# Graph attention on one core: one value chunk instead of two ahead of the last graph's scores, its adjacency load ahead of the block moves, and ScalarE's moves issued in two runs

## The chip, the cores and the metric

The kernel runs on one NeuronCore of one Trainium2 chip. The metric is device time in microseconds (us). A kernel's time is the median of several runs; one further execution was taken with the hardware profiler, and all durations here come from that one.

## The reference

There are B = 32 independent graphs, each with 512 nodes of 512 features. For each graph x and its 0/1 adjacency matrix adj, in fp32:

```
Q, K, V = x @ Wq, x @ Wk, x @ Wv
sc  = (Q @ K^T) / sqrt(512)
sc  = where(adj == 0, -inf, sc);  rows that are masked throughout become 0
w   = softmax(sc)
y   = x + (w @ V) @ Wo + bo
out = layer_norm(y) * gamma + beta
```

## The kernel before

**Tiling.** P = 128 partitions; a 512 x 512 matrix is R = C = 4 chunks of 128 x 512. The weights are folded at the start into m_qk = Wq Wk^T and m_vo = Wv Wo, so a graph needs four matrix products: queries (x times m_qk), scores (queries times x), values (x times m_vo) and attention (probabilities times values). Each fp32 operand is kept as a high and a low part in the fp32r type, and a product is the sum of three: high by high, high by low, low by high. A chunk of a product is therefore 4 x 3 = 12 matmuls of 128x128 by 128x512 into one PSUM bank (`product`, lines 231 to 237, and `attend`, lines 256 to 263). The eight banks are used as `left` and `right`, four each.

**Who does what.** ScalarE makes the high parts (`high`, line 334) and the exponentials (line 341). VectorE makes the low parts by subtraction (`low`, line 450), turns the adjacency into an additive mask in place (line 458), masks the scores in PSUM and takes the row maxima (line 470), and transposes the probabilities in blocks of 32 x 32 (`turn`, line 475). The blocks still have to change partitions; this is done by 16 DMAs of 64 KB from `blocks` to `p_raw` (`move_blocks`, line 164), one for each pair of a 32-partition source and destination. From `p_raw` ScalarE and VectorE make the high and low parts of the transposed probabilities (`high_pt`, `low_pt`), which are the attention's left operand. GpSimd adds x and the bias ahead of the output (line 614) and does part of the layer norm.

**Order.** Every engine runs a list written out by hand, and semaphores join the lists. SP's queue holds the loads, the moves and the stores, in the order in which it issues them; a wait on SP holds everything behind it. The graphs run in a software pipeline in which TensorE does the scores of graph b, the queries and values of graph b + 1 and the attention of graph b. The last two graphs, B - 2 and B - 1, are written out (TensorE from line 314, ScalarE from line 413, VectorE from line 573, SP from line 215). There the values of graph B - 1 are divided into two runs of chunks, `early` and `late` (line 136): TensorE does the early chunks, then the scores of graph B - 1, then the late chunks, then the attention of graph B - 2 into `left` and that of B - 1 into `right`. Attention chunk i of graph B - 2 needs the bank of value chunk i, so it waits for that chunk's low part.

The moves of the last graph are shared: SP issues eight (`sync_quadrants`), and ScalarE the other eight from its own queue (`scalar_quadrants`, lines 427 to 431), after the first late value chunk's eviction and before the second's. Both wait until all four chunks of the last graph's probabilities are turned (`turned`) and until the low parts of the graph before are made (`pt_lo`). `high_pt(..., last=True)` waits for all 16 moves; its result goes to the buffers of the queries, `q_t`.

**The end.** `end_output` (lines 564 to 571) does, on VectorE, for one chunk of 128 rows: the sum with the scaled attention product (line 499), its statistics (504), their aggregation (507), and the subtraction of the mean with the product by gamma (570). There are eight such chunks. GpSimd computes the reciprocal deviation from the aggregate (lines 646 and 648), ScalarE scales by it (440), GpSimd adds beta (652), and SP stores the chunk (225); for the last two chunks VectorE does the scaling and the beta itself (line 600). In VectorE's list the four `low_pt` of the last graph stand in two pairs, the first pair after output chunk 0 and the second after chunk 1 (lines 584 to 592).

Of the kernel before, what the change touches and what calls it, by code (L numbers as in the profile page):

```python
# [17 lines left out]
def graph_attention(nc, xT, x, adj, wqT, wkT, wvT, wo, bo, gamma, beta, out):  # L18
    B, L, D = x.shape
    C = D // P  # L20
    R = L // P
# [10 lines left out]
    with ExitStack() as ctx:  # L32
# [6 lines left out]
        def split_pair(name):  # L39
            return sb(name + "_hi", [P, C, D], F32R), sb(name + "_lo", [P, C, D], F32R)  # L40
# [4 lines left out]
        q_t = split_pair("q_t")  # L45
        v = [split_pair(f"v{k}") for k in range(2)]
        p_t = split_pair("p_t")
# [85 lines left out]
        w_part = [v[0], v[1], p_t, q_t]  # L133

        left, right = banks[:4], banks[4:]
        early, late = range(C - 2), range(C - 2, C)
        WARM = 10


        sync_quadrants, scalar_quadrants = range(S // 2), range(S // 2, S)  # L140
# [6 lines left out]
        @block.sync  # L147
        def _(sp):
            def load_xt(b):
                sp.dma_start(x_t_raw[:], xT[b]).then_inc(xt_loaded, 16)  # L150

            def load_adj(b):
                sp.dma_start(adj_raw[:], adj_rows[b]).then_inc(adj_loaded, 16)

            def load_x(b, par):
                sp.dma_start(y[par][:], x_rows[b]).then_inc(x_loaded, 16)

            def move_blocks(b, first=False, quadrants=range(S)):
                sp.wait_ge(turned, STEPS * b + STEPS)
                if not first:  # L160
                    sp.wait_ge(pt_lo, STEPS * b)
                for s in quadrants:
                    for t in range(S):
                        sp.dma_start(p_raw[Q * s:Q * s + Q, t], blocks[Q * t:Q * t + Q, s]).then_inc(moved, 16)

            def next_adj(b):
                sp.wait_ge(masked, STEPS * b + STEPS)
                load_adj(b + 1)

            def next_xt(b):  # L170
                sp.wait_ge(xt_lo, STEPS * b + 3 * STEPS)
                load_xt(b + 3)

            def store_and_load(b, par):
                sp.wait_ge(out_ready, STEPS * b)
                sp.dma_start(out_rows[b - 1], y[1 - par][:]).then_inc(stored, 16)
                sp.wait_ge(stored, 16 * b)
                load_x(b + 1, 1 - par)

            def graph(b, par):  # L180
                move_blocks(b)
                next_adj(b)
                next_xt(b)
                store_and_load(b, par)

            for k in range(2 * C):
                for w in (2 * (k // C), 2 * (k // C) + 1):
                    c = k % C
                    if k == 0 and w == 1:
                        continue  # L190
                    sp.dma_start(w_raw[w][:, c, :], w_src[w][P * c:P * c + P, :]).then_inc(w_loaded[k], 16)
            load_xt(0)
            for row, tile in ((gamma, gamma_bc), (beta, beta_bc), (bo, bo_bc)):
                sp.dma_start(tile[:], row.rearrange("(a d) -> a d", a=1).broadcast_to([P, D])).then_inc(ln_loaded, 16)
            load_adj(0)
            sp.wait_ge(xt_lo, STEPS)
            load_xt(1)
            load_x(0, 0)
            sp.wait_ge(w_lo, 4 * C)
            sp.wait_ge(x_loaded, 16)  # L200
            load_x(1, 1)
            sp.wait_ge(xt_lo, 2 * STEPS)
            load_xt(2)
            move_blocks(0, first=True)
            next_adj(0)
            next_xt(0)
            with sp.Fori(1, B - 5, 2) as b:
                graph(b, 1)
                graph(b + 1, 0)
            graph(B - 5, 1)  # L210
            graph(B - 4, 0)
            move_blocks(B - 3)
            next_adj(B - 3)
            store_and_load(B - 3, 1)
            move_blocks(B - 2)
            next_adj(B - 2)
            store_and_load(B - 2, 0)
            move_blocks(B - 1, quadrants=sync_quadrants)
            for g in range(2):
                for i in range(R):  # L220
                    if g == 0 or i < R - by_vector:
                        sp.wait_ge(end_out, R * g + i + 1)
                    else:
                        sp.wait_ge(end_chunk_out, i - (R - by_vector) + 1)
                    sp.dma_start(out_rows[B - 2 + g][:, i, :], y[g][:, i, :]).then_inc(end_stored, 16)
            sp.wait_ge(stored, 16 * (B - 2))
            sp.wait_ge(end_stored, 32 * R)
# [104 lines left out]
        def _(act):  # L332
            def high(dst, src, signal):
                act.activation(dst, src, ACT.Copy).then_inc(signal, 1)  # L334
# [4 lines left out]
            def exponential(b, par, i, half):  # L339
                act.wait_ge(masked, STEPS * b + i + 1)  # L340
                act.activation(probs[:, i, :], half[i][:], ACT.Exp, bias=neg_max[:, par, i:i + 1],  # L341
                               scale=-1.0, accum_out=row_sum[:, par, i:i + 1]).then_inc(exp_done, 1)
# [11 lines left out]
            def high_v(b, par, m, half):  # L354
                act.wait_ge(v_ps, STEPS * b + m + 1)
                high(v[par][0][:, m, :], half[m][:], v_hi)

            def high_pt(b, i, p_pair, last=False):
                if last:
                    act.wait_ge(moved, MOVES * b + END_MOVES)  # L360
                    act.wait_ge(moved_scalar, END_MOVES)
                else:
                    act.wait_ge(moved, MOVES * b + MOVES)
                high(p_pair[0][:, i, :].rearrange("p (k s j) -> p s k j", k=R, s=S), p_raw[:, :, i, :, :], pt_hi)
# [52 lines left out]
            exponential(B - 2, 0, 3, left)  # L417
            for e in range(C):
                high_q(B - 1, e, right)
            for i in range(R):  # L420
                high_pt(B - 2, i, p_t)
            for m in early:
                high_v(B - 1, 1, m, left)
            for i in range(R):
                exponential(B - 1, 1, i, right)
            high_v(B - 1, 1, late[0], left)
            act.wait_ge(turned, STEPS * B)
            act.wait_ge(pt_lo, STEPS * (B - 1))
            for s in scalar_quadrants:
                for t in range(S):  # L430
                    act.dma_start(p_raw[Q * s:Q * s + Q, t], blocks[Q * t:Q * t + Q, s]).then_inc(moved_scalar, 16)  # L431
            for m in late[1:]:
                high_v(B - 1, 1, m, left)
            for i in range(R):
                high_pt(B - 1, i, q_t, last=True)
# [12 lines left out]
        def _(dve):  # L448
# [33 lines left out]
            def low_v(b, par, m, half):  # L482
                dve.wait_ge(v_hi, STEPS * b + m + 1)
                low(v[par][1][:, m, :], half[m][:], v[par][0][:, m, :], v_lo)

            def low_pt(b, i, p_pair):
                dve.wait_ge(pt_hi, STEPS * b + i + 1)
                split = [t[:, i, :].rearrange("p (k s j) -> p s k j", k=R, s=S) for t in p_pair]
                low(split[1], p_raw[:, :, i, :, :], split[0], pt_lo)
# [64 lines left out]
            def all_masked(b, par, half):  # L554
                mask_scores(b, par, 0, half)
                mask_scores(b, par, 1, half)
                turn(b, 0)
                mask_scores(b, par, 2, half)
                turn(b, 1)
                mask_scores(b, par, 3, half)  # L560
                turn(b, 2)
                turn(b, 3)

            def end_output(g, i, half):
                b = B - 2 + g
                chunk = y[g][:, i, :]
                output(b, g, i, half)
                moments(b, g, i)
                dve.wait_ge(moments_ready, STEPS * b + i + 1)
                dve.scalar_tensor_tensor(chunk, chunk, mean_var[:, g, i, 0:1], gamma_bc[:],  # L570
                                         ALU.subtract, ALU.mult).then_inc(end_scaled, 1)

            all_masked(B - 2, 0, left)
            for e in range(C):
                low_q(B - 1, e, right)
            for i in range(R):
                low_pt(B - 2, i, p_t)
            additive_mask(B - 1)
            for m in early:
                low_v(B - 1, 1, m, left)  # L580
            all_masked(B - 1, 1, right)
            for m in late:
                low_v(B - 1, 1, m, left)
            inverse_sums(B - 2, 0)
            end_output(0, 0, left)
            low_pt(B - 1, 0, q_t)
            low_pt(B - 1, 1, q_t)
            end_output(0, 1, left)
            low_pt(B - 1, 2, q_t)
            low_pt(B - 1, 3, q_t)  # L590
            end_output(0, 2, left)
            end_output(0, 3, left)
            inverse_sums(B - 1, 1)
            for i in range(R):
                end_output(1, i, right)
# [91 lines left out]
```

## Time and profile before

| | |
|---|---|
| median of 3 runs | 1432.54 us (1432.52 to 1434.24) |
| the profiled execution's own time | 1432.64 us |
| its span, first to last instruction | 1430.8 us |
| TensorE busy | 1419.1 us, 99% of the span |
| VectorE busy | 842.5 us, 59% |
| ScalarE busy | 485.6 us, 34% |
| GpSimd busy | 553.3 us, 39% |
| TensorE's mean granted clock | 0.998 of full speed |

The profiled execution's time is longer than its span by what lies before the first and behind the last instruction, 1.84 us. A matmul row in the timeline has a duration of 0.39 us, but matmuls overlap, so TensorE's pace is read from the starts of successive rows. Times in the rows are microseconds from the start of the span. A bracket at the end of a row tells how long the engine was idle before it and what released it. DMA issues are rows of the issuing engine's queue (SPq, ACTq), and their duration is that of issuing, not of the transfer.

### The profile page before, as it was taken

What the parts mean: (1) busy time and instruction counts of PE and PEld (TensorE: products, weight loads), DVE (VectorE), ACT (ScalarE), POOL (GpSimd) and SP (SyncE); (2) the same over time, 40 slices, a digit from 0 to 9 for tenths busy, and PEclk for the clock granted to TensorE, in tenths of its full rate; (3) what the DMA queues carried; (4) which work ended last, traced back from release to release, by engine and by line L of the source; (5) the groups of instructions that cost most, each with busy time, mean ns of one, the idle gap of its engine ahead of it and who ended that gap; (6) DMA issues with size and microseconds to landing.
All of it is one profiled execution on the core that took longest, in us unless ns stands there. A gap on an engine that the chain in (4) does not pass through costs nothing.

```text
span 1430.8 us, 17643 instructions
## 1 busy us (share of the span) xinstructions
PE 1419.1 (99%) x6250; PEld 1174.2 (82%) x6250; DVE 842.5 (59%) x1635; ACT 485.6 (34%) x919; POOL 553.3 (39%) x517
## 2 busy tenths in 40 slices
PE   9999999999999999999999999999999999999997
PEld 7888888888888888888888888888888888888886
DVE  5455655656556556556566556565565565665647
ACT  4332343332433323433323333234333234333232
POOL 1113344423344323444233444233443334442325
PEclk9999999999999999999999999999999999999999
DMA  7124432344432344323344323444323443234332
GB/s 286 49 70 148 147 108 72 124 136 147 130 93 94 125 145 147 117 83 108 131 147 146 95 81 124 139 147 119 97 97 126 147 147 115 70 121 134 118 118 89
DMA packets 82721, 173.02 MB, mean 121 GB/s; under 512 B 10640, under 2 KB 10640, under 8 KB 78608
## 3 DMA queue, kind: packets, MB, share of 16 engines
q1 hardware_dynamic: 82176, 172.01, 37.5%
q10 hardware_dynamic: 528, 0.79, 0.2%
q8 instruction: 10, 0.16, 0.0%
q14 instruction: 7, 0.06, 0.0%
HBM read 105.64 MB, written 33.55 MB: 97 GB/s over the span
## 4 chain that ended last, share of the span: by engine, by line
PE 97%; DVE 1%; ACTq 0%; DMA 0%; issue 0%; ACT 0%; DVEq 0%
PE bank L235 24%; PE bank L236 24%; PE bank L234 24%; PE bank L261 8%; PE bank L262 8%; PE bank L260 8%; PE bank L276 1%; PE bank L280 1%; PE bank L281 1%; DVE y L499 0%; DVE stats L504 0%; ACTq L431 0%; DVE y L570 0%; DMA blocks<-in_wkT 0%; DVE q_t_lo L450 0%
## 5 line engine op out<-in xcount | busy, mean ns | idle before, releaser
L614 POOL TENSOR_TENSOR y<-y,bo_bc 128x512 f32<-128x512 f32 x128 | 162.0, 1297 | 677.6 <-DMA y<-in_x 677.6
L341 ACT ACTIVATE probs<-bank,neg_max 128x512 f32<-128x512 f32 x128 | 87.6, 684 | 525.1 <-DVE neg_max L470 525.1
L628 POOL TENSOR_TENSOR y<-y,gamma_bc 128x512 f32<-128x512 f32 x120 | 151.6, 1296 | 123.0 <-ACT y L347 123.0
L234 PE MATMUL bank<-x_t_hi,m_qk_hi 128*128 128x512 f32 x512 | 199.2, 389 | 0.0
L235 PE MATMUL bank<-x_t_lo,m_qk_hi 128*128 128x512 f32 x512 | 199.2, 389 | 0.0
L236 PE MATMUL bank<-x_t_hi,m_qk_lo 128*128 128x512 f32 x512 | 199.2, 389 | 0.0
L234 PE MATMUL bank<-m_vo_hi,x_t_hi 128*128 128x512 f32 x512 | 199.2, 389 | 0.0
L235 PE MATMUL bank<-m_vo_lo,x_t_hi 128*128 128x512 f32 x512 | 199.2, 389 | 0.0
L236 PE MATMUL bank<-m_vo_hi,x_t_lo 128*128 128x512 f32 x512 | 199.2, 389 | 0.0
L234 PE MATMUL bank<-x_t_hi,q_t_hi 128*128 128x512 f32 x512 | 199.2, 389 | 0.0
L235 PE MATMUL bank<-x_t_lo,q_t_hi 128*128 128x512 f32 x512 | 199.2, 389 | 0.0
L236 PE MATMUL bank<-x_t_hi,q_t_lo 128*128 128x512 f32 x512 | 199.2, 389 | 0.0
L260 PE MATMUL bank<-v_hi,p_t_hi 128*128 128x512 f32 x496 | 192.9, 389 | 0.0
L261 PE MATMUL bank<-v_lo,p_t_hi 128*128 128x512 f32 x496 | 192.9, 389 | 0.0
L262 PE MATMUL bank<-v_hi,p_t_lo 128*128 128x512 f32 x496 | 192.9, 389 | 0.0
L470 DVE CUSTOM_DVE_ANT_0 bank<-bank,adj_raw 128x512 f32<-128x512 f32 x128 | 89.0, 696 | 163.5 <-issue 163.5
L631 POOL TENSOR_TENSOR y<-y,beta_bc 128x512 f32<-128x512 f32 x120 | 177.3, 1508 | 0.0
L450 DVE TENSOR_TENSOR x_t_lo<-x_t_raw,x_t_hi 128x512 fp32r<-128x512 f32 x128 | 156.4, 1224 | 0.0
L450 DVE TENSOR_TENSOR v_lo<-bank,v_hi 128x512 fp32r<-128x512 f32 x128 | 88.2, 690 | 113.9 <-ACT v_hi L334 113.8
L499 DVE SCALAR_TENSOR_TENSOR y<-bank,row_inv,y 128x512 f32<-128x512 f32 x128 | 96.0, 750 | 97.3 <-PE bank L262 97.2
L450 DVE TENSOR_TENSOR q_t_lo<-bank,q_t_hi 128x512 fp32r<-128x512 f32 x128 | 88.1, 688 | 87.6 <-ACT q_t_hi L334 87.6
L334 ACT ACTIVATE q_t_hi<-bank 128x512 fp32r<-128x512 f32 x128 | 76.6, 598 | 178.8 <-PE bank L236 178.8
(76 smaller groups left out, 2056.4 us busy)
## 6 DMA issues: line engine op xcount, KB each, us to landing
x_t_raw<-in_xT SPq DMA_DIRECT2D x32, 1024.0 KB, 8.4
adj_raw<-in_adj SPq DMA_DIRECT2D x32, 1024.0 KB, 5.6
y<-in_x SPq DMA_DIRECT2D x32, 1024.0 KB, 5.0
p_raw<-blocks SPq DMA_DIRECT2D x504, 64.0 KB, 2.0
out_y<-y SPq DMA_DIRECT2D x30, 1024.0 KB, 10.4
out_y<-y SPq DMA_DIRECT2D x8, 256.0 KB, 2.0
probs<-in_wqT SPq DMA_DIRECT2D x4, 256.0 KB, 4.1
p_raw<-in_wvT SPq DMA_DIRECT2D x4, 256.0 KB, 5.7
```

The costliest lines, as they stand in the source:

```text
L234: pe.matmul(bank[:], a_hi[:, c, a_cols], b_hi[:, c, :], start=(c == 0), stop=False)
L235: pe.matmul(bank[:], a_hi[:, c, a_cols], b_lo[:, c, :], start=False, stop=False)
L236: last = pe.matmul(bank[:], a_lo[:, c, a_cols], b_hi[:, c, :], start=False, stop=(c == C - 1))
L260: pe.matmul(half[i][:], p_hi[:, i, cols(j)], v_hi_part[:, j, :], start=(j == 0), stop=False)
L261: pe.matmul(half[i][:], p_hi[:, i, cols(j)], v_lo_part[:, j, :], start=False, stop=False)
L262: done = pe.matmul(half[i][:], p_lo[:, i, cols(j)], v_hi_part[:, j, :], start=False, stop=(j == R - 1))
L450: dve.tensor_tensor(dst, src, high_part.bitcast(F32), ALU.subtract).then_inc(signal, 1)
L470: dve.tensor_tensor_reduce(bank[:], bank[:], mask_add[:, i, :], -SCALE, 3.0e38, ALU.add, ALU.min, neg_max[:, par, i:i + 1]).then_inc(maske ...
L499: dve.scalar_tensor_tensor(y[par][:, i, :], half[i][:], row_inv[:, par, i:i + 1], y[par][:, i, :], ALU.mult, ALU.add).then_inc(y_ready, 1)
L614: pool.tensor_tensor(y[par][:, i, :], y[par][:, i, :], bo_bc[:], ALU.add).then_inc(resid_ready, 1)
L628: pool.tensor_tensor(y[par][:, i, :], y[par][:, i, :], gamma_bc[:], ALU.mult).then_inc(scaled, 1)
L631: pool.tensor_tensor(y[par][:, i, :], y[par][:, i, :], beta_bc[:], ALU.add).then_inc(out_ready, 1)
```

## The change

It touches four lists, at the last two graphs alone. (1) `early` becomes one value chunk and `late` three; TensorE's code is the same but runs over these ranges. (2) On SP, the load of the last graph's adjacency is issued ahead of the 16 moves of graph B - 2 instead of behind them. (3) On ScalarE, the early value chunk is evicted ahead of the high parts of graph B - 2's probabilities; ScalarE's eight moves of the last graph are issued as two runs of four, each followed by the eviction of a late value chunk, the third late chunk after both. (4) On VectorE, the additive mask of the last graph and the early value chunk come ahead of the low parts of graph B - 2's probabilities; the four low parts of the last graph's probabilities come ahead of all output chunks, where they stood in pairs after chunks 0 and 1.

```diff
-        early, late = range(C - 2), range(C - 2, C)
+
+        early, late = range(1), range(1, C)
...
+            next_adj(B - 2)
             move_blocks(B - 2)
-            next_adj(B - 2)
             store_and_load(B - 2, 0)
...
-            for i in range(R):
-                high_pt(B - 2, i, p_t)
             for m in early:
                 high_v(B - 1, 1, m, left)
             for i in range(R):
+                high_pt(B - 2, i, p_t)
+            for i in range(R):
                 exponential(B - 1, 1, i, right)
-            high_v(B - 1, 1, late[0], left)
             act.wait_ge(turned, STEPS * B)
             act.wait_ge(pt_lo, STEPS * (B - 1))
-            for s in scalar_quadrants:
+            for k, s in enumerate(scalar_quadrants):
                 for t in range(S):
                     act.dma_start(p_raw[Q * s:Q * s + Q, t], blocks[Q * t:Q * t + Q, s]).then_inc(moved_scalar, 16)
-            for m in late[1:]:
+                high_v(B - 1, 1, late[k], left)
+            for m in late[len(scalar_quadrants):]:
                 high_v(B - 1, 1, m, left)
...
-            for i in range(R):
-                low_pt(B - 2, i, p_t)
             additive_mask(B - 1)
             for m in early:
                 low_v(B - 1, 1, m, left)
+            for i in range(R):
+                low_pt(B - 2, i, p_t)
             all_masked(B - 1, 1, right)
             for m in late:
                 low_v(B - 1, 1, m, left)
             inverse_sums(B - 2, 0)
-            end_output(0, 0, left)
-            low_pt(B - 1, 0, q_t)
-            low_pt(B - 1, 1, q_t)
-            end_output(0, 1, left)
-            low_pt(B - 1, 2, q_t)
-            low_pt(B - 1, 3, q_t)
-            end_output(0, 2, left)
-            end_output(0, 3, left)
+            for i in range(R):
+                low_pt(B - 1, i, q_t)
+            for i in range(R):
+                end_output(0, i, left)
```

## Rows read from the trace of the kernel before

**Rows 1.** The page, part 1: busy us (share of the span) xinstructions, by engine
```profile
PE 1419.1 (99%) x6250; PEld 1174.2 (82%) x6250; DVE 842.5 (59%) x1635; ACT 485.6 (34%) x919; POOL 553.3 (39%) x517
```

**Rows 2.** Chain that ended last, in order of time: start us, us, engine, tile, line
```profile
1396.91 0.24 PE bank L236
...
1401.71 0.62 ACTq L431
1402.38 0.61 ACT v_hi L334
...
1403.82 0.76 DVE y L499
```

**Rows 3.** Timeline of TensorE, last graph: start us, us, engine, line, operation, out<-in
```profile
1383.38 0.39 PE L234 MATMUL bank<-x_t_hi,q_t_hi 128*128 128x512 f32 x1
...
1394.26 0.39 PE L234 MATMUL bank<-m_vo_hi,x_t_hi 128*128 128x512 f32 x1
...
1399.70 0.39 PE L260 MATMUL bank<-v_hi,p_t_hi 128*128 128x512 f32 x1
...
1421.23 0.39 PE L262 MATMUL bank<-v_hi,q_t_lo 128*128 128x512 f32 x1
```

**Rows 4.** Timeline of VectorE, last two graphs: [idle before <-releaser] at the end
```profile
1367.27 0.69 DVE L470 CUSTOM_DVE_ANT_0 bank<-bank,adj_raw 128x512 f32<-128x512 f32 x1 [1.40 <-issue]
...
1378.77 0.69 DVE L450 TENSOR_TENSOR q_t_lo<-bank,q_t_hi 128x512 fp32r<-128x512 f32 x1 [2.03 <-ACT q_t_hi L334]
1381.70 2.50 DVE L450 TENSOR_TENSOR p_t_lo<-p_raw,p_t_hi 128x512 fp32r<-128x512 f32 x4 [2.24 <-ACT p_t_hi L334]
1386.43 1.23 DVE L458 TENSOR_SCALAR adj_raw<-adj_raw 128x2048 f32<-128x2048 int32 x1 [2.23 <-DMA adj_raw<-in_adj]
...
1394.46 0.69 DVE L470 CUSTOM_DVE_ANT_0 bank<-bank,adj_raw 128x512 f32<-128x512 f32 x1 [1.40 <-issue]
...
1396.06 0.71 DVE L475 STREAM_TRANSPOSE blocks<-probs 128x512 f32<-128x512 f32 x1 [0.28 <-ACT probs L341]
...
1406.25 1.28 DVE L450 TENSOR_TENSOR q_t_lo<-p_raw,q_t_hi 128x512 fp32r<-128x512 f32 x2
1407.45 0.74 DVE L499 SCALAR_TENSOR_TENSOR y<-bank,row_inv,y 128x512 f32<-128x512 f32 x1
...
1409.88 2.38 DVE L450 TENSOR_TENSOR q_t_lo<-p_raw,q_t_hi 128x512 fp32r<-128x512 f32 x2
1412.18 0.74 DVE L499 SCALAR_TENSOR_TENSOR y<-bank,row_inv,y 128x512 f32<-128x512 f32 x1
...
1424.49 0.74 DVE L499 SCALAR_TENSOR_TENSOR y<-bank,row_inv,y 128x512 f32<-128x512 f32 x1
```

**Rows 5.** Timeline of ScalarE (ACTq: its DMA queue), last two graphs
```profile
1381.04 2.20 ACT L334 ACTIVATE p_t_hi<-p_raw 128x512 fp32r<-128x512 f32 x4 [2.30 <-DMA p_raw<-blocks]
...
1397.18 0.60 ACT L334 ACTIVATE v_hi<-bank 128x512 fp32r<-128x512 f32 x1 [1.15 <-PE bank L236]
1397.24 5.09 ACTq L431 DMA_DIRECT2D p_raw<-blocks  x8
...
1403.86 2.19 ACT L334 ACTIVATE q_t_hi<-p_raw 128x512 fp32r<-128x512 f32 x4 [0.88 <-DMA p_raw<-blocks]
```

**Rows 6.** Timeline of SP's DMA queue, last two graphs: us is the issuing of all xcount
```profile
1369.60 10.02 SPq L164 DMA_DIRECT2D p_raw<-blocks  x16
1379.66 0.58 SPq L153 DMA_DIRECT2D adj_raw<-in_adj  x1
1380.29 0.53 SPq L176 DMA_DIRECT2D out_y<-y  x1
1390.40 0.37 SPq L156 DMA_DIRECT2D y<-in_x  x1
1396.80 5.18 SPq L164 DMA_DIRECT2D p_raw<-blocks  x8
```

**Rows 7.** Timeline of GpSimd, last graph
```profile
1395.47 5.04 POOL L614 TENSOR_TENSOR y<-y,bo_bc 128x512 f32<-128x512 f32 x4 [21.25 <-DMA y<-in_x]
...
1410.35 1.36 POOL L652 TENSOR_TENSOR y<-y,beta_bc 128x512 f32<-128x512 f32 x1
```

## The prediction

> **What bounds the kernel now.** The page comes first, with busy time by engine [rows 1]: TensorE is busy for 1419.1 of 1430.8 us. So little done beside it can pay before it has ended; what can shrink is the stretch from its last matmul to the last store. The second view is the chain in order of time over the last graph [rows 2]: behind TensorE at 1396.91 it runs through ScalarE's queue, where eight DMA issues stand, then a value eviction at 1402.38, and from 1403.82 VectorE's outputs. The third is TensorE's timeline [rows 3]: the last graph's scores start at 1383.38, its two late value chunks at 1394.26, the attention products at 1399.70, and the last matmul at 1421.23. The scores' 48 matmuls take 10.88 us, the values' 24 take 5.44 and the 95 steps from the first attention matmul to the last take 21.53: 0.227 us apart in each, so without a gap, and a product of 12 takes 2.72 us. The fourth is VectorE's timeline [rows 4], beside ScalarE's [rows 5] and those of SP [rows 6] and GpSimd [rows 7].
>
> A reader of VectorE's timeline sees the backlog. The last output chunk's product ends at about 1421.46 (the last start plus 0.23), and VectorE follows a finished product by 0.20 us: the scores end at 1394.26 and the mask reads them at 1394.46. It could take that chunk at 1421.66; it takes it at 1424.49, **2.83 us late** [rows 3, 4]. Two things make the backlog: the first chunk is taken at 1403.82, and four low halves of the last probabilities stand between chunks, for 1407.45 - 1406.25 = 1.20 us and 1412.18 - 1409.88 = 2.30 us.
>
> The profiled execution took 1432.64 us, 1.84 more than its span and 0.10 above the median of 1432.54. A measurement of this kernel can tell about 0.2% from no change, which is 2.87 us.
>
> **TensorE's order.** The first value run has one chunk instead of two, so the scores start at 1383.38 - 2.72 = 1380.66 and end at 1391.54; the value chunks that follow are three instead of two and end at 1399.70 as before. The sum on TensorE is zero, if its waits are met. The scores need the last low half of the queries: 1378.77 + 0.69 = 1379.46, 1.2 us ahead [rows 4]. The first attention product needs only value chunk 0; chunks 1 to 3 are due 2.72 us apart, at 1402.42, 1405.14 and 1407.86, and by the steps below their low halves are done by 1398, 1400.7 and 1401.3.
>
> **Adjacency ahead of the moves.** SP's moves of the graph before the last begin at 1369.60, take 10.02 us to issue, and only then comes the adjacency at 1379.66, whose mask starts at 1386.43 [rows 4, 6]. Its wait, on the last masked scores, is met before the probabilities are turned, at 1367.27 + 0.69, so it is issued at about 1368; 6.8 us (1379.66 to 1386.43) put it at 1375. Its issue of under 0.6 us fits before the moves at 1369.6. The mask (1.23 us) then follows the query halves, 1379.46 to 1380.7. The price is that 16 moves share the queue with 1 MB. Lower bound: none, they land at 1381.04 as now. Upper bound: from 1375 they drain no faster than they are issued now, 10.0 us, and land 1.4 us later (1379.62 to 1381.04), so 1386.4. I take the lower: in the last graph two queues issue 16 moves in 5.5 us (1396.80 to 1402.33) and the last lands 1.5 us later [rows 5, 6], so the backlog of some eight moves can be caught up by 1381. What waits behind them, in order: the high and low halves (first low half 0.66 us after landing, 2.50 us in all), then three masks and two turns ahead of the last mask, 3 x 0.69 + 2 x 0.71 = 3.49 us. The last mask can't start before 1391.54 + 0.20 = 1391.74, so the moves may land as late as 1391.74 - 6.65 = 1385.1. The upper bound therefore costs 1.3 us in the turn. The Trainium skill's page DMA: Bandwidth & Descriptors, section Queues, rings and completion order, says that each engine consumes a queue's descriptors in ring order, which speaks against putting the load first. By that rule the first moves wait for the load; by the rows the last one is caught up, and both give the forecast unless the upper bound holds.
>
> The store of the graph before and the load of the last x follow the moves, so they start 0.6 us earlier; their 10.1 us (1380.29 to 1390.40) and 5.1 us (to 1395.47) are then upper bounds, since the adjacency no longer precedes the store. GpSimd's residual (5.04 us) ends by 1400 [rows 6, 7]. On VectorE and ScalarE one value chunk moves ahead of the probability halves: it is finished at 1380.66, evicted by 1381.5, and delays those halves by 0.5 us, inside the margin above.
>
> **The turn and the moves of the last graph.** From the last mask to the end of the last turn it now takes 1394.46 to 1396.77, 2.31 us [rows 4]. From 1391.74 that ends at 1394.05, 2.72 us earlier. SP's eight moves issue in 5.18 us, to 1399.26. ScalarE's eight take 5.09, or 0.636 each [rows 5]. They now come as four (to 1396.63), the eviction of chunk 1 (dispatched within 0.1 us, as at 1397.18), and four (to 1399.28). Chunk 2 is evicted at 1399.33, and chunk 3 at 1399.90, when its product is done. The last issue is followed by the first high half after 1403.86 - 1402.33 = 1.53 us: 1400.81. Splitting the run costs nothing beyond 0.1 us, as the moves' landing covers the evictions. Without that cover each 0.6 us eviction would go to the low halves.
>
> **VectorE's order.** The low half of chunk 3 is now followed by the first output 1.44 us after its eviction began (1402.38 to 1403.82); from 1399.90 that frees VectorE at 1401.34. The first low half of the probabilities follows its high half by 0.66 us (1381.04 to 1381.70): 1401.47. Four take 2.40 us at the 0.60 each of the pair from 1406.25 to 1407.45. So the first output is taken at 1403.87, as late as today, but with all four low halves done. Two output steps of 2.43 us (1403.82 to 1406.25) and the 12.31 us from the third output to the last (1412.18 to 1424.49) give 1421.04. This is 0.62 us before TensorE lets it go at 1421.66, so **TensorE becomes the bound**. Everything behind the last output, 1424.49 to the end, keeps its length.
>
> The low halves' other price is the 1.10 us by which the second pair exceeds the first: GpSimd's 1.36 us addition at 1410.35 lies across it [rows 4, 7]. Lower bound 0, with GpSimd without work at 1401.5 to 1403.9, between the residual and the first output's variance; upper bound 1.10 for each low half that meets a GpSimd instruction. I take 0, since the residual ends earlier than now. The Trainium skill's page SBUF — State Buffer, section Who interferes with whom, says that a VectorE instruction with two SBUF inputs and a GpSimd instruction that reads SBUF exclude each other for a whole instruction. By it a late residual would cost up to 4.40 us, which takes back the gain and more; by the rows it has ended.
>
> **Sum.** TensorE 0; VectorE's last output 1424.49 to 1421.66, -2.83; tail 0. The profiled execution becomes 1432.64 - 2.83 = 1429.81, and the median 1432.54 - 2.83 = 1429.71. That is 0.198% and cannot be more by this chain, since TensorE has no gap to give. It lies at the edge of what can be told from no change.
>
> **Rivals.** *VectorE stays the bound.* The first low half starts more than 0.62 us late, because the moves behind the adjacency drain slowly (turn 1.3 us later, 0.7 lost, result 1430.4) or because one or two low halves meet GpSimd (1.10 or 2.20, result 1430.2 to 1431.3). For it speaks the small margin; against it the catching up and the earlier residual. Chance 0.18.
>
> *The scores don't come earlier in effect.* If the query halves ended 2.7 us later than 1379.46, or the mask came late, the turn would end at 1396.77 as now. Then ScalarE's second run ends at 1402.0, the low halves run 1404.2 to 1406.6, the last output is taken at 1423.75, and the time is 1431.8. The timeline's 1.2 us and the mask's 4 us of margin speak against it. Chance 0.05.
>
> *Slower: the first outputs wait for the last move.* Today output 0 runs ahead of the low halves; now all eight outputs stand behind four low halves, and these behind all 16 moves. If the moves meet 1 MB transfers as the store did, 10.1 us from issue to landing, the last one, issued at 1398.65, lands at 1408.8, 8.0 us after 1400.81; less 0.62 of margin, 7.4 us are lost, and the time is 1429.7 + 7.4 = 1437.1. It decides from a landing at 1400.81 + 0.62 + 2.83 = 1404.3. The x load would have to be in flight past 1399; it has landed at 1395.47 at the latest now and is issued earlier. Chance 0.05.
>
> **How the numbers follow.** The forecast has 0.72 and gives 1429.7, own range 1429.3 to 1430.1 by the spread of undisturbed times. Within it the limit of 2.87 us lies 0.04 us beyond the forecast, so a little under half of it, 0.34, counts as faster; the rest with the first two rivals makes 0.61 for no change, and 0.05 slower. The range of 1429.2 to 1431.3 takes in the forecast and most of the first rival.
>
> **What would show it.** In the changed profile: scores of the last graph at 1380.66 with no gap on TensorE; adjacency issued at about 1368 and its mask before 1381; ScalarE's queue in two runs of four around 2.5 us from 1394.1; four low halves together at about 1401.5 in 2.4 to 2.5 us; the last output waiting for TensorE, at 1421.7. Wrong would be a low half of over 1 us, a first high half after 1401.5, a gap on TensorE, or VectorE still without a wait before its last output.

## The result and the profile after

The changed kernel takes 1429.76 us (median of 15 runs, 1429.43 to 1431.41) against 1432.49 us (15 runs) of the kernel before: 2.73 us less, a ratio of 0.9982 with a 95% interval from 0.9975 to 0.9989. The forecast was 1429.71; that the two agree to 0.05 us is partly luck, as the kernel before took 1432.49 here and not the 1432.54 from which the forecast started, and the gain is 2.73 us where 2.83 was forecast. In each of the two sets, three of the 15 runs are some 1.5 to 2 us longer than the others, which makes the ranges wide. The change is clear of zero, and at 0.18% to 0.19% it lies inside the 0.2% that the prediction counted as no change.

The zero of a span differs by some tenths of a us from profile to profile; in the one after, TensorE's last matmul starts at 1421.12 instead of 1421.23, so 0.11 us is to be added ahead of a comparison with the rows of before. Line numbers behind the edit of line 137 are one higher than before, and GpSimd's, which stand behind VectorE's shortened list, three lower; the rows of every run below carry the numbers of its own kernel. TensorE's timeline after, with the scores, the late value chunks, the attention and the last matmul:

```profile
1380.55 0.39 PE L235 MATMUL bank<-x_t_hi,q_t_hi 128*128 128x512 f32 x1
...
1391.43 0.39 PE L235 MATMUL bank<-m_vo_hi,x_t_hi 128*128 128x512 f32 x1
...
1399.59 0.39 PE L261 MATMUL bank<-v_hi,p_t_hi 128*128 128x512 f32 x1
...
1421.12 0.39 PE L263 MATMUL bank<-v_hi,q_t_lo 128*128 128x512 f32 x1
```

The scores start one product earlier than in [rows 3] (1380.55 + 0.11 against 1383.38), and attention starts at the same time. The starts are 10.88 us apart from scores to values, and three products follow in 8.16 us: there is no gap. The chain that ended last, after (start us, us, engine, tile, line):

```profile
1421.29 0.24 PE bank L263
1421.55 0.76 DVE y L500
1422.34 0.69 DVE stats L505
...
```

It now comes from TensorE straight to the last output; in [rows 2] it left TensorE at 1396.91 and ran through ScalarE's queue and all eight outputs. SP's DMA queue, after:

```profile
1367.94 0.37 SPq L154 DMA_DIRECT2D adj_raw<-in_adj  x1
1369.49 10.03 SPq L165 DMA_DIRECT2D p_raw<-blocks  x16
1379.57 0.58 SPq L177 DMA_DIRECT2D out_y<-y  x1
1384.32 0.38 SPq L157 DMA_DIRECT2D y<-in_x  x1
1393.97 4.97 SPq L165 DMA_DIRECT2D p_raw<-blocks  x8
```

The adjacency is issued at 1367.94, and the moves begin at the same time as before [rows 6]. The store at 1379.57 is waited for at 1384.32 already, 4.75 us later; before it took 10.1 us, with the adjacency just ahead of it. ScalarE, after:

```profile
1381.24 2.19 ACT L335 ACTIVATE p_t_hi<-p_raw 128x512 fp32r<-128x512 f32 x4
...
1393.98 2.72 ACTq L431 DMA_DIRECT2D p_raw<-blocks  x4
1396.74 0.60 ACT L335 ACTIVATE v_hi<-bank 128x512 fp32r<-128x512 f32 x1 [3.54 <-issue]
1396.76 2.51 ACTq L431 DMA_DIRECT2D p_raw<-blocks  x4
1399.32 1.09 ACT L335 ACTIVATE v_hi<-bank 128x512 fp32r<-128x512 f32 x2 [1.97 <-issue]
1400.79 2.19 ACT L335 ACTIVATE q_t_hi<-p_raw 128x512 fp32r<-128x512 f32 x4 [0.39 <-DMA p_raw<-blocks]
```

The probability high halves at 1381.24 have no wait in front of them: they follow the value chunk's eviction, and the 16 moves have landed in spite of the load ahead of them. The two runs of four issues are where the prediction has them; the first takes 2.72 us instead of 2.54. How long the 16 moves took from issue to landing (the view of the tile `p_raw`, 1369 to 1380 us):

```profile
DMA to landing us min/median/max: 2.0/2.0/3.8
```

In order of issue the first six took 3.8, 3.6, 3.2, 2.8, 2.5 and 2.4 us, and all from the seventh on, issued at 1373.2, took 2.0; in the kernel before the first took 1.9 and the others 2.0. VectorE, after:

```profile
1379.27 1.22 DVE L459 TENSOR_SCALAR adj_raw<-adj_raw 128x2048 f32<-128x2048 int32 x1
...
1391.64 0.69 DVE L471 CUSTOM_DVE_ANT_0 bank<-bank,adj_raw 128x512 f32<-128x512 f32 x1 [1.40 <-issue]
...
1393.24 0.71 DVE L476 STREAM_TRANSPOSE blocks<-probs 128x512 f32<-128x512 f32 x1 [0.28 <-ACT probs L342]
...
1401.55 2.50 DVE L451 TENSOR_TENSOR q_t_lo<-p_raw,q_t_hi 128x512 fp32r<-128x512 f32 x4 [0.23 <-ACT q_t_hi L335]
1403.97 0.75 DVE L500 SCALAR_TENSOR_TENSOR y<-bank,row_inv,y 128x512 f32<-128x512 f32 x1
...
1418.83 0.75 DVE L500 SCALAR_TENSOR_TENSOR y<-bank,row_inv,y 128x512 f32<-128x512 f32 x1
...
1421.55 0.75 DVE L500 SCALAR_TENSOR_TENSOR y<-bank,row_inv,y 128x512 f32<-128x512 f32 x1 [0.21 <-PE bank L263]
```

The mask is made just before the scores start, the turn ends at 1393.95, the four low halves stand together and take 2.50 us, and the first output comes at 1403.97, as late as before. The last row holds the result: 0.21 us of waiting for TensorE ahead of the last output, where [rows 4] has none, and the output at 1421.55, 0.43 us behind the start of the last matmul. GpSimd, after:

```profile
1389.70 5.04 POOL L611 TENSOR_TENSOR y<-y,bo_bc 128x512 f32<-128x512 f32 x4 [15.59 <-DMA y<-in_x]
1405.74 0.19 POOL L643 TENSOR_TENSOR var_eps<-mean_var,eps 128x1 f32<-128x1 f32 x1 [11.00 <-DVE mean_var L508]
```

The residual ends at 1394.74, 5.7 us earlier than in [rows 7] after the shift of the zero, and nothing runs on GpSimd until 1405.74, so none of the four low halves is stretched.

### The profile page after: what moved, and what is told of

Read it like the earlier page. It is cut to its first block, busy times and chain, and to the rows that moved or that the text cites. A ratio compares the mean times of both kernels' runs of the same rounds, so it can differ in the third digit from the quotient of the medians.

```text
span 1427.9 us, 17643 instructions
## 1 busy us (share of the span) xinstructions
PE 1419.3 (99%) x6250; PEld 1174.2 (82%) x6250; DVE 841.4 (59%) x1635; ACT 485.9 (34%) x919; POOL 553.3 (39%) x517
## 4 chain that ended last, share of the span: by engine, by line
PE 99%; DMA 0%; ACT 0%; DVE 0%; issue 0%; DVEq 0%; ACTq 0%
PE bank L237 24%; PE bank L235 24%; PE bank L236 24%; PE bank L263 8%; PE bank L262 8%; PE bank L261 8%; PE bank L277 1%; PE bank L282 1%; PE bank L281 1%; DMA blocks<-in_wkT 0%; ACT L335 0%; ACT v_hi L335 0%; DVEq L32 0%; DVE y L500 0%; DVE stats L505 0%
```

## The experiments

All ten are compared with the kernel before on their own chip, 1432.55 to 1432.57 us there. What is called slower or less than the changed kernel is taken against its 1429.76 us, beside which the kernel before took 1432.49; so a difference of under 0.1 us says nothing. TensorE's last matmul starts between 1420.88 and 1421.06 in eight of their profiles; the other two, of the run with adjacency and mask back and of the one with a shorter product, are shifted as a whole by some 1.8 us from the start of the kernel (last section).

**Adjacency back behind the moves.**

```diff
-            next_adj(B - 2)
             move_blocks(B - 2)
+            next_adj(B - 2)
             store_and_load(B - 2, 0)
```

> The changed kernel with one part undone: the last graph's adjacency is issued behind the 16 moves again. Theory (the early load pays for the mask's place ahead of the probability halves): the adjacency lands at about 1386.4, the mask ends at 1387.6, value chunk and four low halves end at 1390.6, three masks and two turns take 3.5 us more, so the last mask starts at 1394.1 instead of 1391.64 and the turn ends 2.4 us later; less a margin of 0.4 us on VectorE, 2.0 us are lost: 1431.8 us. Rival (the load's place is hidden, as the scores end only at 1391.5): no change, 1429.8 us.

Measured: 1431.87 us, 2.11 us slower than the changed kernel. VectorE's timeline:

```profile
1386.16 1.23 DVE L459 TENSOR_SCALAR adj_raw<-adj_raw 128x2048 f32<-128x2048 int32 x1 [6.88 <-DMA adj_raw<-in_adj]
...
1387.91 2.49 DVE L451 TENSOR_TENSOR p_t_lo<-p_raw,p_t_hi 128x512 fp32r<-128x512 f32 x4
...
1395.41 0.71 DVE L476 STREAM_TRANSPOSE blocks<-probs 128x512 f32<-128x512 f32 x1 [0.28 <-ACT probs L342]
...
1403.83 2.50 DVE L451 TENSOR_TENSOR q_t_lo<-p_raw,q_t_hi 128x512 fp32r<-128x512 f32 x4 [0.24 <-ACT q_t_hi L335]
...
1423.40 0.74 DVE L500 SCALAR_TENSOR_TENSOR y<-bank,row_inv,y 128x512 f32<-128x512 f32 x1
```

The mask waits for the load until 1386.16, the low halves of the graph before stand behind it until 1390.3, and the last turn starts at 1395.41 instead of 1393.24. The last output follows at 1423.40. The theory holds, its 2.4 us in the turn measured as 2.2.

**Adjacency and mask both back.** As above, and on VectorE:

```diff
-            additive_mask(B - 1)
             for m in early:
                 low_v(B - 1, 1, m, left)
             for i in range(R):
                 low_pt(B - 2, i, p_t)
+            additive_mask(B - 1)
```

> The changed kernel with the adjacency issued behind the moves again, as in the run that lost 2.1 us by it, and with the additive mask behind the value chunk and the probability low halves on VectorE, as in the kernel before. Theory (the early load is needed only because the mask was put ahead of those halves): mask at 1386.2 to 1387.4, three masks and two turns to 1390.9, so the last mask still starts with its scores at 1391.6 and the turn ends at 1393.9; no loss, 1429.8 us. Rival (a late adjacency itself delays the masks): the last mask starts later than 1392, loss of 0.5 us or more.

Measured: 1429.92 us, within 0.2 us of the changed kernel. VectorE's timeline, in which all is some 1.8 us later:

```profile
1388.11 1.23 DVE L459 TENSOR_SCALAR adj_raw<-adj_raw 128x2048 f32<-128x2048 int32 x1 [1.88 <-DMA adj_raw<-in_adj]
...
1423.30 0.75 DVE L500 SCALAR_TENSOR_TENSOR y<-bank,row_inv,y 128x512 f32<-128x512 f32 x1 [0.21 <-PE bank L263]
```

The mask still waits for the load, but the low halves of the graph before no longer stand behind it, and the last output waits 0.21 us for TensorE, as in the changed kernel. So a late adjacency costs nothing by itself: it was the mask's place in VectorE's list that made the early load necessary.

**ScalarE's moves in one run.**

```diff
-            for k, s in enumerate(scalar_quadrants):
+            for s in scalar_quadrants:
                 for t in range(S):
                     act.dma_start(...)
-                high_v(B - 1, 1, late[k], left)
-            for m in late[len(scalar_quadrants):]:
+            for m in late:
                 high_v(B - 1, 1, m, left)
```

> The changed kernel with ScalarE's eight moves in one run, and all three late value evictions behind them. Theory (the split is worth nothing, since the moves' landing covers the evictions): evictions at 1399.2, 1399.7 and 1400.2, first probability high half at about 1400.8, first low half 1401.8 instead of 1401.55; the 0.25 us lie inside the margin of 0.4 us, so 1429.8 us and the last output still at 1421.55. Rival (the evictions behind eight issues were what held VectorE, as in the kernel before): the first output slips by an eviction or more, 1430.5 us or more.

Measured: 1429.75 us. ScalarE's and VectorE's timelines:

```profile
1393.90 5.30 ACTq L431 DMA_DIRECT2D p_raw<-blocks  x8
1399.24 1.58 ACT L335 ACTIVATE v_hi<-bank 128x512 fp32r<-128x512 f32 x3 [6.12 <-issue]
```

```profile
1401.88 2.50 DVE L450 TENSOR_TENSOR q_t_lo<-p_raw,q_t_hi 128x512 fp32r<-128x512 f32 x4
...
1421.47 0.75 DVE L499 SCALAR_TENSOR_TENSOR y<-bank,row_inv,y 128x512 f32<-128x512 f32 x1
```

Three evictions follow the eight issues, and VectorE comes to the low halves at 1401.88 instead of 1401.55. As the last matmul starts at 1421.05 here and at 1421.12 in the changed kernel, that is 0.40 us later, not the 0.25 expected. The last output is at 1421.47, 0.42 us behind the last matmul's start, as in the changed kernel. The split is worth nothing in time here, but it keeps VectorE's margin: the last output follows the one before it, at 1419.03, by 2.44 us, where a step without a wait takes 2.42, so without the split 0.02 us of margin are left.

**Low halves back in pairs.**

```diff
-            for i in range(R):
-                low_pt(B - 1, i, q_t)
-            for i in range(R):
-                end_output(0, i, left)
+            end_output(0, 0, left)
+            low_pt(B - 1, 0, q_t)
+            low_pt(B - 1, 1, q_t)
+            end_output(0, 1, left)
+            low_pt(B - 1, 2, q_t)
+            low_pt(B - 1, 3, q_t)
+            end_output(0, 2, left)
+            end_output(0, 3, left)
```

> The changed kernel with VectorE's order of before: the four low halves in pairs behind output chunks 0 and 1. Theory (the low halves between the outputs are the backlog, and the second pair meets GpSimd's addition): output 0 at 1402.5, first pair 1.2 us, second pair 2.3 us, last output at 1423.2 instead of 1421.55, so 1431.4 us; one low half of the second pair takes about 1.8 us. Rival A (only the number of operations counts, not the order, and no low half is stretched): last output 1422.1, 1430.3 us. Rival B (TensorE bounds the end in any order): 1429.8 us.

Measured: 1431.39 us, 1.63 us slower. VectorE's timeline:

```profile
1402.42 0.75 DVE L500 SCALAR_TENSOR_TENSOR y<-bank,row_inv,y 128x512 f32<-128x512 f32 x1 [1.28 <-PE bank L263]
...
1404.86 1.28 DVE L451 TENSOR_TENSOR q_t_lo<-p_raw,q_t_hi 128x512 fp32r<-128x512 f32 x2
...
1408.48 2.38 DVE L451 TENSOR_TENSOR q_t_lo<-p_raw,q_t_hi 128x512 fp32r<-128x512 f32 x2
...
1423.10 0.74 DVE L500 SCALAR_TENSOR_TENSOR y<-bank,row_inv,y 128x512 f32<-128x512 f32 x1
```

The first output now waits for TensorE alone and comes at 1402.42. But the pairs take 1.20 and 2.30 us between the outputs, the second one stretched as in [rows 4], and the last output is at 1423.10. GpSimd's addition lies across the second pair:

```profile
1408.95 1.36 POOL L653 TENSOR_TENSOR y<-y,beta_bc 128x512 f32<-128x512 f32 x1
```

Of the four low halves one takes 1.78 us and the others 0.68. Both halves of the theory hold: the place of the low halves, and the meeting with GpSimd.

**Two early chunks again**, so the scores one product later.

```diff
-        early, late = range(1), range(1, C)
+        early, late = range(2), range(2, C)
```

> The changed kernel with two early value chunks again, so that the last graph's scores start one product (2.72 us) later; everything else as changed. Theory (the turn of the last graph starts the chain to the low halves): turn ends at 1396.66 instead of 1393.95, last move lands at 1403.4, low halves 1404.1 to 1406.5, last output 1423.7, loss of 2.2 us: 1431.9 us. Rival (VectorE's order alone made the gain): 1429.8 us.

Measured: 1431.97 us, 2.21 us slower, with the first low half at 1404.11 and the last output at 1423.68, as expected.

**The order of the low halves alone**, in the kernel before: the diff of the pairs, the other way round.

> The kernel before with one part of the change alone: the four low halves ahead of all output chunks. Theory (without the earlier turn the low halves come too late to help): low half of value chunk 3 at 1403.0, first probability low half 1404.5, four take 2.4 us without a stretched one, first output at 1406.9, last at 1424.1 instead of 1424.49: gain of 0.4 us, 1432.1 us. Rival (the order alone makes the gain): 1429.8 us.

Measured: 1432.21 us; 0.36 us is gained, not 2.7. The low halves start at 1404.44, so the first output slips to 1406.85, and what the stretched low half had cost, 1.1 us, is mostly lost again by the 0.84 us in which VectorE now waits for the first high half. By the rows 0.30 us are left: the last output is at 1424.01 with a last matmul at 1421.05, before at 1424.49 with one at 1421.23.

**Two parts alone**, in the kernel before: one early chunk, and the low halves ahead of all outputs.

> The kernel before with two parts of the change alone: one early value chunk, so that the scores start one product earlier, and the four low halves ahead of all outputs; adjacency, mask and ScalarE's single run of eight moves as before. Theory (these two make the whole gain, and the other two guard lists that need no guard): turn ends at 1393.95, ScalarE's moves issue from 1394.4 to 1399.5, last one lands at 1401.05, first low half 1401.9, first output 1404.3, last output at TensorE's pace or within 0.1 us of it: 1429.8 us. Rival (all four parts are needed): 1430.5 us or more.

Measured: 1429.79 us. VectorE's timeline:

```profile
1386.32 1.23 DVE L458 TENSOR_SCALAR adj_raw<-adj_raw 128x2048 f32<-128x2048 int32 x1 [2.30 <-DMA adj_raw<-in_adj]
...
1391.57 0.69 DVE L470 CUSTOM_DVE_ANT_0 bank<-bank,adj_raw 128x512 f32<-128x512 f32 x1
...
1401.84 2.50 DVE L450 TENSOR_TENSOR q_t_lo<-p_raw,q_t_hi 128x512 fp32r<-128x512 f32 x4 [0.27 <-ACT q_t_hi L334]
...
1421.48 0.75 DVE L499 SCALAR_TENSOR_TENSOR y<-bank,row_inv,y 128x512 f32<-128x512 f32 x1
```

The mask waits for the load, at 1386.32, and still the last masked scores come at 1391.57, just in time; the last output is 0.42 us behind the start of TensorE's last matmul at 1421.06. The ratio to the kernel before is 0.9979, interval 0.9970 to 0.9988. The whole gain is made by these two parts. They leave VectorE little margin: the last output follows the one before it, at 1419.00, by 2.48 us, 0.06 more than a step without a wait.

**Three more subtractions on VectorE.**

```diff
+            for c in range(3):
+                dve.tensor_tensor(x_t[0][1][:, c, :], x_t_raw[:, c, :], x_t[0][0][:, c, :].bitcast(F32), ALU.subtract)
             for i in range(R):
                 low_pt(B - 1, i, q_t)
```

> The changed kernel with three further VectorE subtractions of 128x512 ahead of the four low halves, 0.6 us each, on buffers that are no longer used. Theory (TensorE bounds the last output, VectorE has 0.4 us of margin): 1.8 us less 0.23 us of waiting that they fill less 0.41 us of margin, last output 1.16 us later, 1430.9 us. Rival A (VectorE has no margin): 1.57 us, 1431.3 us. Rival B (the margin is over 1.6 us): 1429.8 us.

Measured: 1430.82 us, 1.06 us slower. VectorE's timeline:

```profile
1401.21 1.90 DVE L587 TENSOR_TENSOR x_t_lo<-x_t_raw,x_t_hi 128x512 fp32r<-128x512 f32 x3
1403.02 2.49 DVE L451 TENSOR_TENSOR q_t_lo<-p_raw,q_t_hi 128x512 fp32r<-128x512 f32 x4
...
1422.58 0.74 DVE L500 SCALAR_TENSOR_TENSOR y<-bank,row_inv,y 128x512 f32<-128x512 f32 x1
```

TensorE's last matmul starts at 1420.95 here, 0.17 us earlier than in the changed kernel, so the last output, at 1422.58, is 1.20 us later than there. Of 1.8 us of work 0.6 vanished: 0.23 into a wait and about 0.4 into VectorE's margin behind TensorE.

**A shorter last product.** The last attention chunk leaves out its four matmuls of high probabilities by low values.

```diff
-                    pe.matmul(half[i][:], p_hi[:, i, cols(j)], v_lo_part[:, j, :], start=False, stop=False)
+                    if not short:
+                        pe.matmul(half[i][:], p_hi[:, i, cols(j)], v_lo_part[:, j, :], start=False, stop=False)
...
-                attend(B - 1, 1, right, q_t, i)
+                attend(B - 1, 1, right, q_t, i, short=(i == R - 1))
```

> The changed kernel without the four matmuls of high probabilities by low values in the last attention chunk, which it leaves out; TensorE then ends 0.91 us earlier. Theory (TensorE bounds the last output by 0.41 us only, then VectorE does): gain of 0.41 us, 1429.35 us. Rival A (TensorE alone bounds it): gain of 0.91 us, 1428.85 us. Rival B (VectorE bounds it already): no change, 1429.76 us.

Measured: 1429.61 us, 0.15 us less than the changed kernel, too little to tell 0.41 from none by time. VectorE's timeline, in which all is some 1.8 us later:

```profile
1403.28 2.50 DVE L452 TENSOR_TENSOR q_t_lo<-p_raw,q_t_hi 128x512 fp32r<-128x512 f32 x4 [0.24 <-ACT q_t_hi L336]
...
1420.54 0.75 DVE L501 SCALAR_TENSOR_TENSOR y<-bank,row_inv,y 128x512 f32<-128x512 f32 x1
...
1422.97 0.74 DVE L501 SCALAR_TENSOR_TENSOR y<-bank,row_inv,y 128x512 f32<-128x512 f32 x1
```

From the low halves to the last output it is 19.69 us, in the changed kernel 20.00: 0.31 us less, and no wait ahead of the last row. So VectorE bounds it at once when TensorE ends 0.91 us earlier. The expected 0.41 was too much: the output before the last also waits for TensorE, for 0.12 us (1418.83 against 1416.29 + 2.42), and that product was not shortened.

**A load ahead of the last moves.**

```diff
+            sp.wait_ge(turned, STEPS * B)
+            load_xt(B - 1)
             move_blocks(B - 1, quadrants=sync_quadrants)
```

> The changed kernel with one more load of 1 MB on SP's queue between the end of the last turn and SP's moves of the last graph, into a buffer that is no longer used. Theory (the outputs wait for the last move, so its landing past the margin is lost one for one): 2 MB at the 195 GB/s of adjacency and store before would be through 10.7 us after 1394, at 1404.7; so the first high half comes between 1401.0 and 1404.7 instead of 1400.8, and the time is 1429.8 us plus that delay less 0.41 us, at most 1433.2 us. Rival (moves are bound by their issue alone, a load ahead of them is caught up): first high half at most 0.5 us later, 1429.8 us.

Measured: 1432.67 us, 2.9 us slower; the profiled execution, the shortest of the ten, took 1431.71. ScalarE's timeline of that one:

```profile
1396.34 3.25 ACTq L433 DMA_DIRECT2D p_raw<-blocks  x4
...
1403.24 2.20 ACT L337 ACTIVATE q_t_hi<-p_raw 128x512 fp32r<-128x512 f32 x4 [2.52 <-DMA p_raw<-blocks]
```

The first high half waits 2.52 us for the moves and comes at 1403.24. TensorE's last matmul starts 0.24 us earlier than in the changed kernel, so that is 2.69 us later than there, and the last output, at 1423.58, is 2.27 us later: the delay less 0.4 of margin. In the DMA view the eight moves on SP's queue took 5.2 us from issue to landing in the median and the eight on ScalarE's 5.3, in the changed kernel 2.0 and 2.1; so a load on SP's queue delayed the moves of both. This is the prediction's slower rival made real. In the changed kernel nothing is in flight there, as the x load is issued at 1384.32.

## Why the prediction was right, and where its steps were off

**TensorE's order and the turn.** Both terms came out to a few hundredths: the scores 2.72 us earlier with no gap, the turn's end at 1393.95 + 0.11 against 1394.05. The run with two early chunks shows that this step is needed.

**VectorE's order.** The first output comes 0.21 us later than forecast after the shift of the zero (1403.97 + 0.11 against 1403.87). Of this, 0.09 us are the first high half (1400.79 + 0.11 against 1400.81), behind ScalarE's issues, which ended 0.10 us late; 0.10 are the first low half, which followed the high half by 0.76 us and not by 0.66; and 0.02 are the four low halves, 2.42 us to the first output and not 2.40. The margin ahead of TensorE, forecast as 0.62 us, was 0.41 (0.12 at the output before the last and 0.29 at the last). It sufficed, and the sum was not touched.

**The bound.** That TensorE becomes the bound, and the gain is capped at 2.83 us, is shown by the last output's wait and by the three runs that shift one side: 1.8 us more on VectorE cost 1.2, 2.69 us of late moves cost 2.27, 0.91 us less on TensorE gave 0.31. What lies behind the last output kept its length to the end of the span, 6.3 us before (1430.8 - 1424.49) and after (1427.9 - 1421.55).

**The adjacency.** The cost was rightly put at nothing, but the estimate of its landing was off: 5.4 us behind its issue by the DMA view after, not 6.8, and the store behind the moves 4.75 us, not up to 10.1. Before, these two 1 MB transfers were in flight together. The four other runs with the load behind the moves have 6.7 to 7.1 us and 10.0 to 10.4, the six with it ahead 5.4 to 5.7 and 4.6 to 4.7. The upper bound for the moves, 1386.4, was far off too; they had landed by 1381.24. The load did hold up the first moves: it landed at 1373.3 (1367.94 + 5.4), and so did the first move (1369.49 + 3.8). From the seventh on none was late, so the backlog was caught up by 1373.2, as the prediction chose, and well ahead of the 1381 that it allowed. By the rule of the Trainium skill's page DMA: Bandwidth & Descriptors, section Queues, rings and completion order, on ring order, the first moves wait for the load. The trace agrees, and the last move was not late.

**GpSimd.** No low half met it, as forecast, and the pairs' run shows the price where one does: 1.1 us in the pair at 1408.48, where one low half takes 1.78 us beside GpSimd's addition and the others 0.68. That agrees with the Trainium skill's page SBUF — State Buffer, section Who interferes with whom.

**What the prediction didn't ask** is which parts are needed. It gave the split no gain and the early load no cost, but treated all four as one chain. The runs show that the losses of undoing one part (2.11, 0, 1.63 and 2.21 us) sum to 6.0 us, more than twice the gain, while two parts alone bring all of it. These are the single early chunk, which the title names, and the order of the low halves, which it doesn't. They need each other: the order alone gave 0.36 us, and all but the order (the run with the pairs) 1.16, together 1.52 of 2.73; the early chunk entirely by itself was not run. The early load repairs what the mask's new place would break, and the split keeps VectorE's margin at 0.4 us, which does not show in the time.

## What to carry to other kernels

Where one engine has no gap, look for the moment at which another engine could take its last result and the moment at which it does: the difference caps any gain, and it was met here to 0.1 us. Undo the parts of a change one by one and also build it up from few: a part whose removal costs time may only be mending another part. Work between the last steps of a bounding engine can be moved to where that engine would otherwise wait, and away from the instructions that stretch it, but only if its input is there in time: the same move gave 0.36 us alone and made the full gain once the scores, and so the moves, came one product earlier.

## What the runs showed of the hardware

Two 1 MB transfers that were issued 0.63 us apart on one queue took 6.8 and 10.1 us; 11.6 us apart, with 16 small moves between, they took 5.4 and 4.75 us. Copies of 64 KB issued behind such a load, 0.63 us apart on the same queue, took 3.8 us to land at first and 2.0 from the seventh on; where a load of 1 MB was issued on SP's queue as ScalarE's eight copies began, these were delayed as well (5.3 us in the median instead of 2.1).

Two of the profiles, named above, are shifted by some 1.8 us, and the shift arises in the first 12 us. TensorE's timeline there, of the changed kernel and then of the run with adjacency and mask back:

```profile
6.82 1.19 PE L277 MATMUL bank<-v_hi 128*128 128x512 f32 x4 [0.76 <-ACT v_hi L335]
```

```profile
6.85 2.08 PE L277 MATMUL bank<-v_hi 128*128 128x512 f32 x4 [0.75 <-ACT v_hi L335]
8.73 0.63 PE L281 MATMUL bank<-v_lo,v_hi 128*128 128x512 f32 x1
9.15 0.63 PE L282 MATMUL bank<-v_hi,v_lo 128*128 128x512 f32 x1
```

Behind the same ten warming matmuls the first four take 1.19 us in the one and 2.08 in the other, and there the next follow 0.42 us apart instead of the usual 0.227, until 10.4. The granted clock of the profile in these stretches, 6.2 to 12 us, is 1.00 in both, the 2.4 GHz level. What decides between the two was not tried.
